# Self-attention by two batches with split projections, attended values on four column tiles, split products in both MLPs

**Trace summary.** How to read it: one execution, slowest core, us unless ns; L and a number is a source line. 1 busy time by engine, 2 the same in 40 slices (tenths; PEclk the granted TensorE clock), 3 DMA queues, 4 the chain that set the end, 5 groups by cost and what they waited for, 6 DMA issues and landing times. The chain is left out here.

```text
span 3010.6 us, 51288 instructions
## 1 busy us (share of the span) xinstructions
PE 2726.6 (91%) x18104; PEld 2213.4 (74%) x18104; DVE 1547.1 (51%) x3138; ACT 1284.5 (43%) x3930; POOL 919.8 (31%) x894
## 2 busy tenths in 40 slices
PE   5777766999999999988999888999999999999969
PEld 3555655777777777766777557898998898999846
DVE  5888884454545455445666216544445544444421
ACT  1222221555555555544666224454444444444411
POOL 2333332444444444433555002221222322121100
PEclk8878877999999999998999899999999999999989
DMA  6221221000000000001000212000000000000020
GB/s 200 57 60 42 56 63 52 13 8 9 8 6 11 6 11 6 9 4 43 28 30 25 67 63 85 15 22 8 29 15 15 15 15 22 8 15 3 19 98 21
DMA packets 67526, 96.42 MB, mean 32 GB/s; under 512 B 8977, under 2 KB 52769, under 8 KB 66209
## 3 DMA queue, kind: packets, MB, share of 16 engines
q1 hardware_dynamic: 66032, 84.40, 9.5%
q0 software_dynamic: 1328, 9.96, 0.8%
HBM read 79.67 MB, written 14.68 MB: 31 GB/s over the span
## 5 line engine op out<-in xcount | busy, mean ns | idle before, releaser
L1121 POOL TENSOR_TENSOR l_prob<-l_prob,l_rinv 128x512 f32<-128x512 f32 x256 | 263.4, 1039 | 455.8 <-DVE l_rinv L1054 455.8
L1174 ACT ACTIVATE l_prob<-l_S,l_negmax 128x256 f32<-128x256 f32 x512 | 235.5, 472 | 127.2 <-DVE l_negmax L1050 123.4
L2308 ACT ACTIVATE l_k<-l_J,columns 128x512 f32<-128x512 f32 x128 | 88.0, 688 | 355.1 <-PE l_J L1909 355.0
L2175 DVE TENSOR_TENSOR l_att_lo<-l_C,l_att_hi 128x512 fp32r<-128x512 f32 x128 | 88.6, 692 | 261.1 <-ACT l_att_hi L2329 261.1
L932 PE MATMUL l_J<-l_z,region 128*128 128x128 f32 x1024 | 212.3, 289 | 10.2 <-DMA l_u<-ctx_dram 10.2
L2322 ACT ACTIVATE l_prob<-l_S,l_negmax 128x129 f32<-128x129 f32 x512 | 181.4, 368 | 89.2 <-DVE l_negmax L2160 81.5
L2247 POOL TENSOR_TENSOR l_learned<-l_prob,l_rinv 128x4 f32<-128x4 f32 x128 | 26.0, 203 | 612.9 <-DVE l_rinv L2171 610.5
L933 PE MATMUL l_J<-l_u,region 128*128 128x128 f32 x1024 | 199.2, 276 | 0.0
L1060 DVE COPY l_probT<-l_T 128x512 f32<-128x512 f32 x128 | 88.6, 692 | 214.2 <-PE l_C L972 206.7
L1478 POOL TENSOR_TENSOR l_prob<-l_prob,l_rinv 128x512 f32<-128x512 f32 x128 | 132.9, 1039 | 161.8 <-DVE l_rinv L1434 159.7
L2155 DVE TENSOR_SCALAR l_q<-l_J,l_bqs 128x512 f32<-128x512 f32 x128 | 95.8, 748 | 164.2 <-PE l_J L1909 164.2
(11 more groups left out here) (280 smaller groups left out, 7365.2 us busy)
## 6 DMA issues: line engine op xcount, KB each, us to landing
region<-v_dram SPq DMA_DIRECT2D x32, 512.0 KB, 5.1
hidden<-l_out SPq DMA_DIRECT2D x32, 128.0 KB, 1.7
region<-l_wq_dram POOLq DMA_DIRECT2D x2, 1536.0 KB, 11.5
region<-l_wi_dram POOLq DMA_DIRECT2D x2, 1536.0 KB, 14.7
l_x<-x_dram SPq DMA_DIRECT2D x8, 256.0 KB
v_dram<-l_v SPq DMA_DIRECT2D x16, 128.0 KB, 1.9
l_x_again<-x_dram SPq DMA_DIRECT2D x8, 256.0 KB
hidden<-l_out SPq DMA_DIRECT2D x8, 256.0 KB, 5.9
```

Source lines behind the costliest of these rows:

```text
L1121: pool.tensor_tensor(pr, pr, rinv[:, n, :].unsqueeze(2).broadcast_to([P, 2, L]), ALU.mult).then_inc(prob_ready, 1)
L1174: last = act.activation(prob[:, n % 4, it, :], S[n % 2][:, it, :], ACT.Exp, bias=negmax[:, n, it:it + 1], accum_out=rowsum[:, n, it:it + 1])
```

**Timings so far.**

| | value |
|---|---|
| median of three runs | 3008.09 us |
| the profiled execution's own time | 3012.41 us |
| its span in the trace | 3010.6 us |
| TensorE matmul (PE) busy | 2726.6 us (91%), 18104 instructions |
| TensorE weight load (PEld) busy | 2213.4 us (74%) |
| VectorE (DVE) busy | 1547.1 us (51%) |
| ScalarE (ACT) busy | 1284.5 us (43%) |
| GpSimd (POOL) busy | 919.8 us (31%) |
| mean granted TensorE clock | 0.954 of full |

**Task.**

```python
# second layer: tokens 0..127 use Wqkv0/Winj0, tokens 128..255 use Wqkv1/Winj1
for i in range(2):
    h = einsum('od,bdl->bol', Wq_list[i], z1ss[:, :, s:e])
    h = h + einsum('od,bdl->bol', Wi_list[i], u1ss[:, :, s:e])
q, k, v = split(concatenate(chunks, axis=2), 3, axis=1)      # 16 heads of 64
prob = softmax(einsum('bndi,bndj->bnij', q + r_w_bias, k) / 8, axis=-1)
attn_vec = einsum('bnij,bndj->bndi', prob, v)
x = einsum('od,bdl->bol', Wo, attn_vec) + bo + z1ss
out = (x - mean(x)) * rsqrt(var(x) + 1e-5)                   # over the 128 channels
# MLPs (256 -> 1024 -> 256)
out = gelu(norm(x) @ w1 + b1) @ w2 + b2 + residual
```

**Patch.**

- The self-attention takes two batches at a time: sixteen slots, two of them (one for each batch) for each pair of heads. A q or k projection is now three float32r products of 256 columns (128 tokens of two batches) for each of its two inputs and its two token halves. Its weights are split once, when the layer starts, by ScalarE (high) and by VectorE and GpSimd (low); z and u are split for every pair of batches. v stays float32.
- The attended values go to four column tiles of 32 where there were two of 64.
- The product with `wo`, the mean, the variance and the broadcast go over 512 columns; the first comes in two parts, in slots 2 and 3.
- Both MLPs use three float32r products for one of float32. Weights are split at the start, `xnT` and `hT` on the way: gelu goes to a ring of three tiles, ScalarE copies it to the high half, VectorE subtracts. The transposes of the next four batches come between the two halves of `Y`. The last MLP loads its weights beside its first input.

```diff
@@ deq_attention
-    J_GROUPS = [("q", 0), ("k", 0), ("q", 1), ("v", 0, 0), ("k", 1), ("v", 1, 0), ("q", 2), ("k", 2), ("v", 0, 1), ("q", 3), ("v", 1, 1), ("k", 3)]
-    EARLY = {6: 0, 7: 1}
-    FIRST = {0: 2, 1: 4, 2: 6, 3: 7, 4: 9, 5: 11}
-    SECOND = {0: 3, 1: 5, 3: 8, 4: 10}
-    TAIL_SLOT = {2: WO, 3: MEAN, 4: VAR, 5: BCAST}
+    FIRST = {14: ("q", 0), 15: ("k", 0)}
+    for t in range(1, M):
+        FIRST[2 * t - 2], FIRST[2 * t - 1] = ("q", t), ("k", t)
+    V_SLOTS = [14, 15, 0, 1, 4, 5, 6, 7]
+    TAIL_SLOT = {3: WO, 8: MEAN, 9: VAR, 11: BCAST}
+    PIECES, BY_DVE = M, 4
...
-                    for mm in range(2):
-                        f0 = (0 if kind[0] == "q" else H * D) + (2 * kind[1] + mm) * P
-                        for s in range(2):
-                            o = bank[:, mm * L + s * P:mm * L + (s + 1) * P]
-                            pe.matmul(o, w["wq"][s][:, f0:f0 + P], z[:, p, s * P:(s + 1) * P], start=True, stop=False)
-                            last = pe.matmul(o, w["wi"][s][:, f0:f0 + P], u[:, p, s * P:(s + 1) * P], start=False, stop=True)
+                    for s in range(2):
+                        o = bank[:, s * L:(s + 1) * L]
+                        for n, (m_hi, m_lo) in enumerate(((z_hi, z_lo), (u_hi, u_lo))):
+                            s_hi, s_lo = (tile[:, 2 * s + n, f0:f0 + P] for tile in (w_hi, w_lo))
+                            m_hi, m_lo = (tile[:, p, s].rearrange("p b t -> p (b t)") for tile in (m_hi, m_lo))
+                            pe.matmul(o, s_hi, m_hi, start=(n == 0), stop=False)
+                            pe.matmul(o, s_hi, m_lo, start=False, stop=False)
+                            last = pe.matmul(o, s_lo, m_hi, start=False, stop=(n == 1))
...
                 for jt in range(2):
-                    for i in range(2):
-                        n = 2 * p + i
-                        last = pe.matmul(C[D * i:D * i + D, p % 2, :], v[:, jt, n * D:(n + 1) * D], probT[:, i, jt, :], start=(jt == 0), stop=(jt == 1))
+                    for half in range(2):
+                        for i in range(2):
+                            at, f0 = D * i + 32 * half, (2 * t + i) * D + 32 * half
+                            last = pe.matmul(C[at:at + 32, bb, :], v[:, bb, jt, f0:f0 + 32], probT[:, i, jt, :], start=(jt == 0), stop=(jt == 1))
@@ gelu_mlp
+            def thrice(o, stationary, moving, start, stop):
+                (s_hi, s_lo), (m_hi, m_lo) = stationary, moving
+                pe.matmul(o, s_hi, m_hi, start=start, stop=False)
+                pe.matmul(o, s_hi, m_lo, start=False, stop=False)
+                return pe.matmul(o, s_lo, m_hi, start=False, stop=stop)
...
-                        last = pe.matmul(H[m % 4][:], w["w1"][:, kt, m * P:(m + 1) * P], xnT[:, kt, :], start=(kt == 0), stop=(kt == KT - 1))
+                        last = thrice(H[m % 4][:], (w1_hi[:, kt, cols], w1_lo[:, kt, cols]), (xnT_hi[:, kt, :], xnT_lo[:, kt, :]), kt == 0, kt == KT - 1)
                     last.then_inc(h_ready, 1)
-                if new is not None:
-                    prepare(new)
                 for pair in range(G // 2):
+                    if pair == 1 and new is not None:
+                        prepare(new)
...
-                            last = pe.matmul(Y[pair][:, k, :], hT[:, m, g * P:(g + 1) * P], w["w2"][:, m, :], start=(m == 0), stop=(m == M - 1))
+                            last = thrice(Y[pair][:, n, :], (hT_hi[:, m, tokens], hT_lo[:, m, tokens]), (w2_hi[:, m, :], w2_lo[:, m, :]), m == 0, m == M - 1)
...   (VectorE)
+            def split_hidden(i, m):
+                dve.wait_ge(h_hi_ready, per_batch(i, M, m + 1))
+                dve.tensor_tensor(hT_lo[:, m, :], h[:, m % RING, :], hT_hi[:, m, :].bitcast(F32), ALU.subtract).then_inc(h_lo_ready, 1)
             def main(i, new):
+                for m in range(M):
+                    split_hidden(i, m)
                 if new is not None:
                     prepare(new)
...   (ScalarE)
-                    act.activation(hT[:, m, :], H[m % 4][:], gelu, bias=w["b1"][:, m:m + 1]).then_inc(h_done, 1)
+                    act.activation(h[:, m % RING, :], H[m % 4][:], gelu, bias=w["b1"][:, m:m + 1]).then_inc(h_done, 1)
+                    if m:
+                        high(m - 1)     # act.activation(hT_hi[:, m, :], h[:, m % RING, :], ACT.Copy)
```

More of the change, by code:

```diff
@@ L914, in _, with split_weights, project @@
         def _(pe):
-            def project(b, g):
-                kind = J_GROUPS[g]
-                bank, p = J[g % 2], parity(b)
+            def split_weights(n):
+                if n < BY_DVE:
+                    pe.wait_ge(w_lo_ready[0], n + 1)
+                else:
+                    pe.wait_ge(w_lo_ready[1], n - BY_DVE + 1)
+            def project(b, kind):
+                g, p = J_AT[kind], parity(b)
+                bank = J[g % 2]
                 if g == 0:
-                    pe.wait_ge(zu_loaded[p], per_batch(before_of_parity(b), 32, 32))
+                    pe.wait_ge(zu_ready, per_batch(b, 2, 2))
@@ L934, in project @@
-                last.then_inc(j_ready, 1)
[L936 to L941, removed]
+                    _, bb, s, c = kind
+                    cols = slice(c * 512, (c + 1) * 512)
+                    pe.matmul(bank[:], z[:, p, s, bb, :], w["v"][:, 2 * s, cols], start=True, stop=False)
@@ new lines, in project @@
+                    last = pe.matmul(bank[:], u[:, p, s, bb, :], w["v"][:, 2 * s + 1, cols], start=False, stop=True)
+                else:
+                    t = kind[1]
+                    if isinstance(b, int) and b == 0:
+                        split_weights(2 * (t // 2) + (kind[0] == "k"))
+                    f0 = (H * D if kind[0] == "k" else 0) + t * P
+                    for s in range(2):
[6 more added lines that the diff above has]
+                            last = pe.matmul(o, s_lo, m_hi, start=False, stop=(n == 1))
@@ L942, in scores @@
+                last.then_inc(j_ready, 1)
+            def scores(b, slot):
+                t, bb = slot // B2, slot % B2
+                if bb == 0:
+                    pe.wait_ge(q_lo_ready, per_batch(b, M, t + 1))
+                    pe.wait_ge(k_ready, per_batch(b, M, t + 1))
+                pe.wait_ge(exp_done, per_batch(b, NN, 2 * slot + 2))
                 for it in range(2):
-                    tokens = slice(it * P, (it + 1) * P)
                     for term, (qs, ks) in enumerate(((q_hi, k_hi), (q_hi, k_lo), (q_lo, k_hi))):
@@ L946, in scores, with transposes @@
                             rows = slice(D * i, D * i + D)
-                            last = pe.matmul(S[i][:, it, :], qs[rows, p, tokens], ks[rows, p, :], start=(term == 0), stop=(term == 2))
+                            last = pe.matmul(S[i][:, it, :], qs[rows, t % 2, it, bb, :], ks[rows, t % 2, :, bb, :], start=(term == 0), stop=(term == 2))
                             if it == 1 and term == 2:
                                 last.then_inc(scores_ready, 1)
-            def transposes(b, p):
+            def transposes(b, slot):
                 for i in range(2):
-                    n = 2 * p + i
-                    pe.wait_ge(prob_ready, per_batch(b, H, n + 1))
-                    pe.wait_ge(probT_ready[i], per_batch(b, SLOTS, p + 1))
+                    n = 2 * slot + i
+                    pe.wait_ge(prob_ready, per_batch(b, NN, n + 1))
+                    pe.wait_ge(probT_ready[i], per_batch(b, SLOTS, slot + 1))
                     for jt in range(2):
@@ L959, in transposes, with attend @@
                     last.then_inc(t_ready, 1)
[L961 to L966, removed]
+            def attend(b, slot):
+                t, bb = slot // B2, slot % B2
+                if t % 4 == 0:
+                    pe.wait_ge(v_ready, per_batch(b, 8, 4 * (t // 4) + 2 * bb + 2))
+                if bb == 0:
+                    pe.wait_ge(c_used, per_batch(b, M, t + 1))
@@ L973, in attend, with output @@
                 last.then_inc(pv_done, 1)
+            def output(b, part):
+                if part == 0:
+                    pe.wait_ge(l_used, per_batch(b, NL, WO + 1))
+                    pe.wait_ge(c_used, per_batch(b, M, M + 1))
+                for t in range(part * M // 2, (part + 1) * M // 2):
+                    last = pe.matmul(LB[:], w["wo"][:, t, :], attT[:, t, :], start=(t == 0), stop=(t == M - 1))
+                if part == 1:
+                    last.then_inc(l_ready, 1)
             def into_l(b, g):
@@ L976, in into_l @@
                 pe.wait_ge(l_used, per_batch(b, NL, g + 1))
[L977 to L982, removed]
+                if g == MEAN:
+                    last = pe.matmul(LB[:], ones[:], x1[:], start=True, stop=True)
@@ L993, in step @@
             def step(old, b, new):
-                for p in range(SLOTS):
+                for slot in range(SLOTS):
+                    which = new if early(slot) else b
                     if b is not None:
[L996 to L1003, removed]
```

(188 more changed lines are left out.)

297 lines of the change are left out of this document (151 added, 146 removed).

**After the run.** Change in run time: -0.56%.

The changed kernel takes 2988.2 us (median of five runs, 2986.6 to 2989.9) beside 3006.9 us of the kernel before in runs on the same chip: a ratio of 0.9944, with a 95% interval of 0.9929 to 0.9958. That is faster, but by 17 to 19 us and not by 64.

The account below looks back on a forecast made before the run. TensorE, busy 91% of the span, was taken to bound all three changed stages. From 3008 us, 33 us less in the self-attention and 31 us less in the MLPs gave 2944 us, within 2912 to 2982 us.

Parts of the forecast that it names:

- 33 us less were forecast: Self-attention stage: 44 us from cheaper q and k products, less 11 us given back, a gain of 33 us.
- The bound: All three changed stages: TensorE, busy 91% with no other engine above 51%, waits little; its time per product decides.
- The term of the products in the self-attention: Self-attention q and k: sixteen groups per pair of batches go from 28.5 to 23.0 us, 5.4 us less.
- with the first split of the weights and a longer last tail I give back 11 us: Self-attention: 11 us lost, also against scores waiting for k's low half in short slots and new splits of z, u.
- the 44 us of cheaper products: Self-attention: q and k products save 5.4 us for each of eight pairs of batches, 44 us.
- the longer last tail that was forecast: End of the self-attention: a longer last tail, counted within the 11 us given back, without its own size.
- 31 us were forecast: Both MLPs: 44 us from cheaper products, 18 us given back, 5 us from loading the last weights beside its input.
- The products were to give 5.5 us for four batches: MLP products H and Y: 28.1 us become 22.6 us for four batches, eight times, 44 us.
- the 18 us that were counted: MLPs: 18 us go back for transposes waiting on VectorE and more work at the start.
- the wait of the transposes for VectorE: MLPs: VectorE finishes low halves before normalising the next input, so transposes wait some 2 us each time.
- The way to a slower kernel: MLPs: ScalarE's gelu and copy might reload its table; H some 30 us, not 11; kernel 3065 us; slower 0.06.
- The four narrow tiles: Self-attention's attended values: four narrow tiles counted as neither gain nor loss.

**Why the prediction was right in part and wrong in the sum.**

**The main cause of the outcome.** The change gave 28.5 us in the MLPs and nothing in the self-attention, whose span went from 838.2 to 844.3 us. The cheaper products there did what they should, but VectorE's new work of splitting z and u for the next pair of batches was put in front of the row maxima of one short slot. TensorE paused for 2.8 to 2.9 us in that place, once in each of seven pairs (the eighth has no next one), and after six of the seven pauses its granted clock was at half (1.2 GHz) for 3.4 to 6.8 us. With the same work moved to earlier, longer slots alone the kernel took 2955.5 us instead of 2988.2 us, and the self-attention 815.0 us, 23 us less than before, where 33 us less were forecast.

**The bound: right.** TensorE bounds these stages. It was forecast that the engine with 91% of busy time sets the time, so that cheaper products shorten it. What was missing is that a wait of nearly 3 us, in a stage whose clock had stood at full throughout, costs more than its length. With 20 products that nobody reads put in the pause the wait for the maxima was as long as before, the clock stayed at 2.4 GHz, and the kernel took 2975.9 us: 12 us of the loss were the clock alone. The Trainium skill, TensorE: Matmul & The Clock Gate, section "Part 1: The HAM clock gate (the "warmup" mystery)", says that a gate sets the array's clock by how busy it has been; this run agrees with it.

**The term of the products in the self-attention: right.** 5.4 us less for a pair of batches was forecast, from twelve products at 0.12 us in place of eight that took 1.78 us. Added up from start to start, with idle time left out, the q and k products of a pair took 30.2 us before and 24.6 in the kernel with the splits moved: 5.6 us less. A pair that neither a misplaced split nor the end of the loop disturbs takes 96.2 us as a whole, where two batches took 102.6: 6.4 us less.

**The step that failed: "with the first split of the weights and a longer last tail I give back 11 us", under which the new splits of z and u were counted too.** They were named and given no price of their own; what was given back in all, between the 44 us of cheaper products and the measured 6 us of loss, was 50 us and not 11. By the time of such a subtraction alone, the two would have been 0.69 us each. In the loop they take 1.67 and 1.52 us beside GpSimd's work (0.69 and 0.68 at the start of the stage, where GpSimd waits), they stand in front of the maxima on which the chain of the next scores hangs, and they cost 4.6 us a pair with the clock, 27.4 us over six pairs. With the splits in earlier slots the second of them fell where GpSimd had nothing to do and took 0.68 us. By the Trainium skill, SBUF — State Buffer, section "SBUF: two separate sides", VectorE and GpSimd share a pair of ports that one instruction holds as a whole, also where VectorE has two inputs in SBUF and GpSimd's instruction reads SBUF; the lengths of 1.52 us beside GpSimd and of 0.68 without it, for the same subtraction, agree.

**What the 11 us did not hold besides.** The sum of the self-attention by the traces, in us:

| part | before | after | difference |
|---|---|---|---|
| start of the stage to the first scores | 12.3 | 15.8 | +3.5 |
| first two batches | 94.1 | 98.4 | +4.3 |
| twelve batches in the middle | 615.5 | 613.4 | -2.1 |
| last two batches, to their last scores | 96.4 | 87.4 | -9.0 |
| from there to the end of the stage | 19.9 | 29.4 | +9.4 |

The middle holds 38.6 us of gain (615.5 less six times 96.15), 27.4 us for the place of the splits and 9.1 us for two pauses of about 3 us where the loop goes back, as the kernel with the splits moved has them. The kernel before had no such pause, and none was forecast. Between 670 and 1290 us its instruction queue `q8` brought nothing, while that of the changed kernel brought 16 KB of instructions 47 times, at each return of the loop too, and TensorE went on 2.7 to 3.1 us after the start of that transfer. In the first two batches slot 1 takes 14.0 us and not 6.1. Before its first probabilities GpSimd makes four of the eight low halves of the weights, 9.6 us of subtractions, and then issues four transfers of the next layer's weights, 2.3 us; in the rows of waits after (us in total, times, the longest),

```profile
PE l_T L997 <- POOL l_prob L1181: 8.6, 8, 5.5
```

the transposes wait for it up to 5.5 us. That was read from the trace and not tried. The last pair reaches its last scores 9.0 us sooner, and what comes behind them, the output of two batches at once, takes 9.4 us more: the longer last tail that was forecast.

**The MLPs: right in mechanism, and in the sum by two misses that offset each other.** 31 us were forecast and 28.5 came. The products were to give 5.5 us for four batches; `H` and `Y` together took 27.6 us and take 22.9, which is 4.7, or some 37 us over the eight groups and not 44. Less went back than the 18 us that were counted: the wait of the transposes for VectorE, put at some 2 us, is 1.1 to 1.2 us of idle time. With the old MLPs put back the kernel took 3021.9 us. The way to a slower kernel, a reload of ScalarE's table between gelu and the copies, didn't happen: gelu and copy follow each other in 0.69 and 0.62 us, and TensorE's stream of `H` has no gap from them. The 3065 us named for it don't follow from its terms: eight phases of `H` at 19 us more are 152 us, which makes 3096 us of the forecast.

**The four narrow tiles: near enough.** They were counted as neither gain nor loss. The step itself takes the same 1.1 us; with two tiles of 64 the kernel took 2983.9 us, a difference that the intervals leave open. But they double the instructions of that step, and with two tiles the pauses where the loop goes back shrank from about 3 to 0.6 us.

**Left open.** The first layer became 5 us shorter and stayed so in all variants of the changed kernel (491 to 493 us beside 496.4), though none of its code was changed; only its prefetch of the next layer's weights goes in three transfers and not in five. The third layer's attention, unchanged too, became 3 us longer. Neither was tried.

**What to carry to other kernels.**

- Work that is new on an engine at half load has a place as well as a length. Ask what stands behind it in that engine's order, and whether the bounding engine's next instruction hangs on that; then put it where the slot is longest.
- Where the granted clock has stood at full for a whole stage, price a new pause of the bounding engine of nearly 3 us at more than its length: here the pause alone was worth 2.7 us a pair, and with the fall of the clock 4.6.
- Where products become cheaper, a slot can become shorter than the chain of the other engines beside it, and a loop body of more instructions may pause where it goes back. Look in the DMA queues for fetches of instructions inside the loop. Take the time of one steady round and the number of disturbed rounds apart, as two terms.

**What the runs showed of the hardware that was not expected.**

- In the self-attention of the changed kernel and its four variants, each of 24 pauses of 2.89 to 3.21 us between two slots came with 3.4 to 6.8 us at half the granted clock. Of six pauses of 2.71 to 2.77 us four did, and two did not, both in the changed kernel itself. Idle time of 0.33 us in the same place, with products added, did not; nor did the wait of 1.00 us in every batch of the kernel before.
- A float32 subtraction of 128x512 between tiles in SBUF took VectorE 0.68 to 0.69 us alone and 1.38 to 1.68 us beside GpSimd's work. In the kernel with the splits moved the seven of u, with no instruction of GpSimd beside them, took 0.68 us, and the seven of z, beside a multiplication, 1.38 to 1.45.
- TensorE waited with no releaser, 2.7 to 3.2 us long, where a loop body of two pairs went back; 0.6 us with fewer instructions in it, and not at all in the kernel before, whose body held two batches. At each of the ten returns in the five kernels whose body holds two pairs it went on 2.7 to 3.1 us after a 16 KB transfer of the instruction queue `q8` had started; the kernel before had no such transfer from 665.4 to 1291.7 us. The Trainium skill, Runtime: NRT & Kernel Launch, section "Instruction fetch mechanics", says that a taken branch to a page outside the fetch window stops an engine until it is fetched; the transfers at the returns agree with it. The kernel before, with the same kind of loop, shows neither transfer nor pause, so the branch alone doesn't make one here.
